# Batch 1's end in two token halves: roots on ScalarE, both scalings on VectorE, and a last feed-forward tile taken whole in f32

## What was changed

For batch 1's end only: (a) the last GELU tile is one f32 pass of ScalarE per half, with no rounded copy and no subtraction; TensorE multiplies it as f32 with the unrounded weights. (b) The output sums run half by half: all k of half 0, then all k of half 1, then the transposes. (c) VectorE scales both halves; ScalarE's scaling goes. (d) Statistics and aggregates are taken half by half; ScalarE computes sqrt(var + eps) of each half, after a dummy square root behind the last GELU, and VectorE takes the reciprocals behind the statistics of both halves. (e) Half 0 is normalised by ScalarE (Identity with scale and bias) and added by GpSimd; half 1 is normalised (two tiles) and then added (two tiles) by VectorE. SyncE stores half 0, then half 1.

```diff
@@ stores
-                sp.wait_ge(out_ready, n + 1)
+                if n == 2:
+                    sp.wait_ge(out_added, 1)
+                else:
+                    sp.wait_ge(out_ready, min(n + 1, 3))
                 sp.dma_start(out[b][:, tiles], x_sb[:, b, tiles]).then_inc(out_stored, 16)
@@ gpsimd
             inverse_root("out0")
-            inverse_root("out1")
+            half = TILES // 2
+            pool.wait_ge(out_normed, 1)
+            for t in range(half):
+                last = nc.gpsimd.tensor_tensor(x_sb[:, 1, t, :], y[:, t, :], x_sb[:, 1, t, :], ALU.add)
+            last.then_inc(out_added, 1)
@@ tensor: out_sums(b, k, low, halves=None)
-                for n, (bank, t0, t1) in enumerate(OUT_BANKS[b]):
-                    pe.wait_ge(gelu_lo, (2 * b + 1) * KT + k + 1 + (n if b and k == KT - 1 else 0))
-                    last = passes(...)
+                for n in range(len(OUT_BANKS[b])) if halves is None else halves:
+                    if b and k == KT - 1:
+                        pe.wait_ge(gelu_done, 4 * KT + n)
+                        last = nc.tensor.matmul(banks[:, bank, 0:(t1 - t0) * P], ffn_f32[:, cols],
+                                                gelu_f(4 * KT - 1)[:, tokens], start=False, stop=True)
+                    else:
+                        pe.wait_ge(gelu_lo, (2 * b + 1) * KT + k + 1)
+                        last = passes(...)
@@ tensor: the end
-                for k in range(KT):
-                    out_sums(1, k, low)
+                for n in range(len(OUT_BANKS[1])):
+                    for k in range(KT):
+                        out_sums(1, k, low, (n,))
                 turn_out(1)
@@ scalar
-                    nc.scalar.activation(h2_hi[:, o, tokens], bank, ACT.Gelu, scale=scale)
                     act.wait_ge(gelu_lo, n - 1)
                     nc.scalar.activation(gelu_f(n)[:, tokens], bank, ACT.Gelu, scale=scale).then_inc(gelu_done, 1)
...
+            act.wait_ge(eps_made, 1)
+            nc.scalar.activation(std[:, TILES:], eps_col[:], ACT.Sqrt)
+            for n, (_, t0, t1) in enumerate(OUT_BANKS[1]):
+                act.wait_ge(ln_mean, LAST_NORM + n + 1)
+                nc.scalar.activation(std[:, t0:t1], meanvar[:, t0:t1, 1], ACT.Sqrt, bias=eps_col[:]).then_inc(std_made, 1)
             bank, t0, t1 = OUT_BANKS[1][0]
-            act.wait_ge(out_full, 2)
-            nc.scalar.activation(oT[:, t0 * P:t1 * P], banks[:, bank, 0:(t1 - t0) * P], ACT.Copy,
-                                 scale=scales[:, 4 * KT:]).then_inc(y_scaled_act, 1)
+            act.wait_ge(half_scaled, 1)
+            for t in range(t0, t1):
+                last = nc.scalar.activation(y[:, t, :], banks[:, bank, (t - t0) * P:(t - t0 + 1) * P], ACT.Identity,
+                                            scale=rstd[:, t:t + 1], bias=veps[:, t:t + 1])
+            last.then_inc(out_normed, 1)
@@ vector
-            gelu_low_last()
             scale_out(1)                             # now a scaling of 256 columns for each half
-            norm_out(1)
-            scale_and_add("out1", 1, 2, out_ready)
+            for n, (_, t0, t1) in enumerate(OUT_BANKS[1]):
+                dve.wait_ge(out_turned, n + 2)
+                for t in range(t0, t1):
+                    last = nc.vector.bn_stats(stats[:, t, :], out_rows(1, t))
+                last.then_inc(ln_stats, 1)
+                dve.wait_ge(ln_stats, LAST_NORM + n + 1)
+                for t in range(t0, t1):
+                    last = nc.vector.bn_aggr(meanvar[:, t, :], stats[:, t, :])
+                last.then_inc(ln_mean, 1)
+            half = TILES // 2
+            for n in range(2):
+                rows = slice(n * half, (n + 1) * half)
+                dve.wait_ge(std_made, n + 1)
+                nc.vector.reciprocal(rstd[:, rows], std[:, rows]).then_inc(std_inverse, 1)
+                dve.wait_ge(std_inverse, n + 1)
+                if n == 0:
+                    nc.vector.scalar_tensor_tensor(out=veps[:, rows], in0=meanvar[:, rows, 0], scalar=-1.0, in1=rstd[:, rows],
+                                                   op0=ALU.mult, op1=ALU.mult).then_inc(half_scaled, 1)
+            for t in range(half, TILES):
+                last = nc.vector.tensor_scalar(y[:, t, :], out_rows(1, t), meanvar[:, t, 0:1], rstd[:, t:t + 1],
+                                               ALU.subtract, ALU.mult)
+            last.then_inc(last_normed, 1)
+            dve.wait_ge(last_normed, 1)
+            for t in range(half, TILES):
+                last = nc.vector.tensor_tensor(x_sb[:, 1, t, :], y[:, t, :], x_sb[:, 1, t, :], ALU.add)
+            last.then_inc(out_ready, 1)
```

More of the change, by code:

```diff
@@ L107 @@
 W_CUT = W_ALL // W_PIECES
-NORMS = ("in0", "in1", "y0", "ffn0", "y1", "ffn1", "out0", "out1")
+NORMS = ("in0", "in1", "y0", "ffn0", "y1", "ffn1", "out0")
+LAST_NORM = len(NORMS)
 NORMED = ("in1", "ffn0", "ffn1")
@@ L221, in build @@
         rstd = sb("rstd", [P, TILES])
+        std = sb("std", [P, TILES + 1])
+        eps_col = sb("eps_col", [P, 1])
         rstd_in = sb("rstd_in", [P, BATCHES, TILES])
@@ L279, in build @@
         centred = sem("centred")
+        eps_made = sem("eps_made")
+        std_made = sem("std_made")
+        std_inverse = sem("std_inverse")
+        out_normed = sem("out_normed")
+        out_added = sem("out_added")
         f_full = [sem(f"f_full{r}") for r in range(len(F_BANKS))]
@@ L314, in build @@
         y_scaled = sem("y_scaled")
-        y_scaled_act = sem("y_scaled_act")
+        half_scaled = sem("half_scaled")
+        last_normed = sem("last_normed")
         out_turned = sem("out_turned")
@@ L816, in hidden_last, with out_sums @@
                     last.then_inc(hidden_full, 1)
-            def out_sums(b, k, low):
+            def out_sums(b, k, low, halves=None):
                 if k == 0 and b:
@@ L826, in out_sums @@
                 cols = slice(W_AT["w3"] + k * D, W_AT["w3"] + (k + 1) * D)
-                for n, (bank, t0, t1) in enumerate(OUT_BANKS[b]):
-                    pe.wait_ge(gelu_lo, (2 * b + 1) * KT + k + 1 + (n if b and k == KT - 1 else 0))
+                for n in range(len(OUT_BANKS[b])) if halves is None else halves:
+                    bank, t0, t1 = OUT_BANKS[b][n]
                     tokens = slice(t0 * P, t1 * P)
-                    last = passes(banks[:, bank, 0:(t1 - t0) * P], cols, h2_hi[:, k, tokens], h2_lo[:, k, tokens],
-                                  k == 0, k == KT - 1, low)
+                    if b and k == KT - 1:
[4 more added lines that the diff above has]
+                        pe.wait_ge(gelu_lo, (2 * b + 1) * KT + k + 1)
+                        last = passes(banks[:, bank, 0:(t1 - t0) * P], cols, h2_hi[:, k, tokens], h2_lo[:, k, tokens],
+                                      k == 0, k == KT - 1, low)
                     if k == KT - 1:
@@ L838, in turn_out @@
                 for n, (bank, t0, t1) in enumerate(OUT_BANKS[b]):
[L839 to L843, removed]
+                    pe.wait_ge(y_scaled, b + n + 1)
                     for t in range(t0, t1):
@@ L1163, in _ @@
             nc.vector.memset(all_ones[:], 1.0).then_inc(ones_made, 1)
+            nc.vector.memset(eps_col[:], EPS).then_inc(eps_made, 1)
             nc.vector.memset(head_mask[:], 0.0).then_inc(mask_cleared, 1)
@@ L1356, in gelu_low @@
                                         ALU.subtract).then_inc(gelu_lo, 1)
[L1358 to L1364, removed]
             def centre(source):
@@ L1383, in scale_out @@
             def scale_out(b):
[L1385 to L1388, removed]
+                for n, (bank, t0, t1) in enumerate(OUT_BANKS[b]):
+                    dve.wait_ge(out_full, b + n + 1)
+                    nc.vector.tensor_scalar(oT[:, t0 * P:t1 * P], banks[:, bank, 0:(t1 - t0) * P], scales[:, 4 * KT:], None,
+                                            ALU.mult).then_inc(y_scaled, 1)
             def out_rows(b, t):
@@ L1396, in norm_out @@
             def norm_out(b):
[L1397 to L1400, removed]
+                dve.wait_ge(out_turned, 1)
+                for t in range(TILES):
+                    last = nc.vector.bn_stats(stats[:, t, :], out_rows(b, t))
                 last.then_inc(ln_stats, 1)
```

## The program it belongs to

```python
x = x + layernorm(attention(layernorm(x)))           # x: 16 batches, 512 tokens, 128 features; 16 heads, rotary, causal
h = silu((x' @ w1.T) * s1) * ((x' @ w2.T) * s2)      # x' = layernorm(x); w1, w2: 512x128, entries -1, 0, 1
h = gelu((h @ h1.T) * t1)                            # h1: 512x512, exact GELU
h = gelu((h @ h2.T) * t2)                            # h2: 512x512
x = x + layernorm((h @ w3.T) * s3)                   # w3: 128x512; eps 1e-5, no gain or bias
```

## The kernel as it stood

| what | value |
|---|---|
| median of 3 runs (lowest, highest) | 168.1 us (167.64, 168.59) |
| the profiled execution: time, span of its slowest core | 167.44 us, 165.5 us |
| spans of the 8 cores; granted TensorE clock | 163.9 to 165.5 us; 0.971 to 0.977 |
| busy: PE, DVE, ACT, POOL | 89%, 75%, 71%, 47% |
| first half-wide output sum (256 columns) starts, last one starts | 155.60, 157.40 us; one starts each 0.12 us |
| subtraction for the low part of GELU tile 2 ends | 155.93 us |
| scaling (DVE), transposes (PE) start | 157.72, 158.01 us |
| statistics of 4 tiles; their aggregates; eps added; rows centred start | 158.49, 159.41, 159.82, 159.90 us |
| statistics of 4 tiles; aggregates of 4; centring of 4 | 0.89, 0.38, 1.12 us |
| inverse root on POOL | 160.07 us, takes 1.01 us |
| residual added, start; end | 161.19, 162.33 us |

### One profiled run, no edit

The page is one execution under the profiler, slowest core; times in us unless marked ns, Lnnn a source line. Parts: engine busy times, 40 slices in busy tenths (PEclk is TensorE's granted clock), DMA queues, the critical chain, the costliest instruction groups (busy, mean ns, idle before and its releaser), DMA issues.

```text
span 165.5 us, 2893 instructions; the slowest of 8 cores (163.9 to 165.5 us)
## 1 busy us (share of the span) xinstructions
PE 147.1 (89%) x900; PEld 102.7 (62%) x900; DVE 123.5 (75%) x468; ACT 117.9 (71%) x244; POOL 77.1 (47%) x119
## 2 busy tenths in 40 slices
PE   7998984899889999999999997999999999999920
PEld 6477652785555676675574653475588767788910
DVE  5477979477997898897867977749569539467872
ACT  4757869678869989889797476585555497874810
POOL 7408996697970514233053953517662470302020
PEclk9999999659999999999999999999999999999996
DMA  4798020200207152523320000000000000000102
GB/s 124 215 298 281 5 69 0 63 2 0 63 4 207 33 178 63 169 54 80 116 63 2 4 0 0 0 0 4 0 0 0 0 0 4 0 2 0 63 4 67
DMA packets 4242, 9.26 MB, mean 56 GB/s; under 512 B 897, under 2 KB 2178, under 8 KB 4226
## 3 DMA queue, kind: packets, MB, share of 16 engines
q1 hardware_dynamic: 3218, 5.78, 12.3%
q0 software_dynamic: 576, 2.88, 5.6%
q10 hardware_dynamic: 432, 0.39, 0.9%
HBM read 6.69 MB, written 0.52 MB: 44 GB/s over the span
## 4 chain that ended last, share of the span: by engine, by line
PE 57%; DVE 16%; ACT 11%; issue 8%; POOL 4%; POOLq 1%; DVEq 0%; ACTq 0%
PE banks L681 11%; PE banks L719 8%; PE banks L697 8%; PE banks L752 7%; PE banks L753 6%; PE banks L581 5%; DVE banks L1266 5%; PE banks L617 3%; DVE work L1323 2%; PE banks L569 2%; DVE work L1320 2%; PE banks L575 1%; DVE qrows_all L1328 1%; POOL rstd L403 1%; ACT work L983 1%
## 5 line engine op out<-in xcount | busy, mean ns | idle before, releaser
L1266 DVE CUSTOM_DVE_ANT_0 banks<-banks,later 128x128 f32<-128x128 f32 (+3 forms) x128 | 59.5, 515 | 11.1 <-PE banks L681 10.7
L924 ACT ACTIVATE probs<-banks 128x512 f32<-128x512 f32 (+1 forms) x88 | 45.8, 561 | 6.9 <-PE banks L697 6.5
L681 PE MATMUL banks<-alone_all,qT_all 128*128 128x512 f32 (+1 forms) x88 | 40.6, 465 | 2.2 <-DVE rowmax L1266 1.9
L526 POOL TENSOR_SCALAR_AFFINE_SELECT probs<-probs 128x512 f32<-128x512 f32 x32 | 20.2, 637 | 36.9 <-ACT probs L924 36.8
L697 PE MATMUL banks<-qT_exp,alone_all 128*128 128x128 f32 (+3 forms) x128 | 35.6, 338 | 0.9 <-issue 0.7
L681 PEld LDWEIGHTS banks<-alone_all,qT_all 128*128 128x128 f32 x88 | 17.5, 200 | 18.5 <-DVE rowmax L1266 12.1
L697 PEld LDWEIGHTS banks<-qT_exp,alone_all 128*128 128x128 f32 x128 | 23.6, 202 | 4.4 <-issue 1.9
L719 PE MATMUL banks<-probs,v_sb 128*32 128x128 f32 (+3 forms) x256 | 22.2, 441 | 0.7 <-DVE o_tok L1294 0.4
L1266 DVE DVE_READ_ACCUMULATOR2_ANT rowmax<- 128x1 f32 x128 | 17.7, 138 | 0.0
L403 POOL TENSOR_TENSOR rstd<-veps,neg_half 128x4 f32<-128x4 f32 x6 | 6.5, 1078 | 22.0 <-DVE veps L1189 22.0
L753 PE MATMUL banks<-alone_all,w_hi 128*128 128x512 f32 (+1 forms) x48 | 16.3, 354 | 0.0
(11 more groups left out here) (145 smaller groups left out, 276.6 us busy)
## 6 DMA issues: line engine op xcount, KB each, us to landing
ffn_f<-ffn_w SPq DMA_DIRECT2D x4, 704.0 KB, 8.5
w_hi<-ffn_w POOLq DMA_DIRECT2D x4, 704.0 KB, 5.1
alone_all<-kT_flat SPq DMA_DIRECT2D x28, 64.0 KB, 2.0
out<-x_sb SPq DMA_DIRECT2D x4, 128.0 KB, 2.0
x_sb<-x SPq DMA_DIRECT2D x1, 256.0 KB, 3.0
wqkv<-qkv_w ACTq DMA_DIRECT2D x1, 192.0 KB, 2.9
x_sb<-x ACTq DMA_DIRECT2D x1, 128.0 KB, 2.2
x_sb<-x SPq DMA_DIRECT2D x1, 128.0 KB, 2.9
```

Of the source, the lines that this page charges most:

```text
L526: nc.gpsimd.affine_select(out=diag, in_=diag, compare_op=ALU.is_ge, fill=0.0, base=0, pattern=[[0, PER], [1, P]], channel_multiplier=-1).t ...
L681: nc.tensor.matmul(banks[:, BANK_S + n % SRING, 0:len(heads) * nk], qT_max[:, u % 2, qt * P:nk], kT[:, u % KRING, heads[0]:heads[-1] + 1, ...
L924: nc.scalar.activation(probs[:, kt, heads[0]:heads[-1] + 1, 0:nq], banks[:, BANK_E + n % ERING, 0:len(heads) * nq].rearrange("p (h n) -> p ...
L1266: last = nc.vector.tensor_tensor_reduce(score, score, later[:, (TILES - 1 - qt) * P:], 1.0, MASKED, ALU.add, ALU.max, rowmax[:, b, qt, hea ...
```

## Measured

About level: a run takes 0.50% more time than it did.

The changed kernel takes 168.78 us (median of 15 runs, 168.18 to 169.07), the kernel before, run beside it, 167.89 us (15 runs, 167.26 to 168.71). The ratio is 1.0050 with a 95% interval of 1.0034 to 1.0067: slower by half a per cent, 0.84 us of 168 (the ratio less one, times 168 us). In some executions of the experiments the cores of one die showed a lower granted clock and the time was 4 to 12 us longer; all ratios leave these out, the medians do not.

What follows compares the result with a forecast made beforehand. TensorE bounds until 157.40 us, then one chain through VectorE, TensorE, GpSimd and VectorE, then the store. TensorE's +0.4 us and VectorE's 0.6 us earlier finish, with half 0's detour, left about -0.1 us: 168.0 us, range 167.3 to 168.8.

Steps and rivals of the forecast that it cites:

- The store ends the span: Kernel's end: the last store, issued near 162.3 us against 162.4 us before, ends the span; about -0.1 us in all.
- TensorE's part: Last GELU tile: f32 matmul costs 0.43 us against 0.24 us for two rounded passes; +0.4 us over both halves.
- VectorE's part: Batch 1's end: VectorE finishes half 1 near 161.7 us, 0.6 us earlier than before.
- the four tile operations of half 1: VectorE's last work on half 1: four tile operations at 0.28 us each, ending near 161.7 us.
- Half 0's detour: Half 0 over ScalarE (two at 0.36 us) and GpSimd (two at 0.45 us), to about 161.9 us.
- the queue: Last stores: half 0's store stands ahead of half 1's in one queue, at 0.34 us per issue.
- The rival of a table load: Half 0's chain: Identity needing another table adds a 1.28 us load, time 169.3 us; slower by over 0.5% given 0.12.

## Looking back

### Why the prediction was wrong

It forecast no change that shows (168.0 us, about -0.1 us by its sum); measured were +0.5% and 168.78 us, and the ratio's interval leaves no room for "no change". Its forecast of when the last store is issued was nearly right, in part by luck. It failed in what it took as unchanged on both sides of the chain: everything ahead of the end, and the time from the last store's issue to the span's end. In this part "the mark" is the start of the first 256-column pass of the last hidden tile, which both kernels have; times behind it are means of 8 cores.

**The main cause: the data moved, not the work.** The change allocates two small tiles in the middle of the buffers, which puts the feed-forward weights, and every buffer behind them, 64 bytes higher. From then on a 512-column pass of TensorE starts 0.233 us behind the one before instead of 0.227 us, and the feed-forward stretch of batch 1, of which the diff does not touch a line, takes 28.07 us instead of 27.64 us, on every core. With the two tiles alone added to the kernel before, unused, the stretch took 28.07 us and the kernel 1.0021 times the time before (1.0002 to 1.0039). With the same tiles allocated last in the changed kernel the stretch took 27.64 us and the ratio fell from 1.0050 to 1.0003 (0.9977 to 1.0029). The prediction took everything ahead of the end as unchanged. That is the step that failed most.

How much of the loss it is, can be bounded by the mean span over all cores and all runs (8 cores times 10 to 48 runs): 164.96 us before, 165.28 us with the unused tiles, 165.20 us for the changed kernel with the tiles last, 165.69 us for the changed kernel. So the address makes 0.32 us (165.28 less 164.96) to 0.49 us (165.69 less 165.20) of the 0.73 us, two fifths to two thirds of it, and the new end 0.24 to 0.41 us. Each of the four differences is uncertain by about 0.2 us (twice its standard error over the runs is 0.21 to 0.28 us), so the smallest, 0.24 us, is not clear of noise.

**"The store ends the span" was taken as a constant.** The prediction compared the issues of the last store, 162.3 us against 162.4 us, and stopped there. The issue is indeed where it was (8.66 us behind the mark in both), but the span's end is 3.64 us behind it instead of 3.31 us (12.30 and 11.97 less 8.66), in one profile of each. What lies in that time is known. Behind its last transposes TensorE takes a branch, whose record lasts 3.3 to 3.8 us; about 1 us after its start a first fetch of instructions runs, and 2.1 to 2.5 us after the end of that one a second, 16 KB on one DMA engine. On 14 of 16 cores 8 to 26 KB of the stores start only when the second fetch ends, and the span ends 1.6 to 2.2 us behind it. In the changed kernel the scaled second half, for which TensorE waits last, comes later, the first fetch starts at 5.87 us instead of 5.51 us and the second at 9.21 us instead of 8.74 us. That the fetches cost stores time is shown: with one wait added on TensorE in the kernel before, which moved them to 8.3 and 11.6 us and nothing else ahead of the stores, the kernel took 0.9970 times the time before (0.9952 to 0.9989). That the program doesn't need the second fetch itself is shown too: without the last stores the span ended 8.90 us behind the mark, before that fetch was over.

That the later fetch makes the remaining 0.24 to 0.41 us is not shown, and that cause stays open. No run moved the fetch by itself in the changed kernel, and one run speaks against a fixed price: with the two tiles allocated last the first fetch started at 5.87 us as well (the second at 9.02 us), but the span ended 3.36 us behind the last store's issue, hardly later than the 3.31 us of before. Part of the rest is the issue of the last store: it came at 8.66 us, against 8.48 us in the kernel before with the unused tiles, and at 8.72 us with the tiles last, against 8.66 us before.

The Trainium skill ("Runtime: NRT & Kernel Launch", section on instruction fetch mechanics) says that each sequencer fetches its program in blocks of 16 KiB over its own DMA queue, mostly hidden, and that a taken branch to code outside the blocks at hand must wait for a fetch. The trace agrees with the block (packets of 0.02 MB in the instruction queue) and with the wait (3.5 us for this branch against 0.09 us for the other record of its line); here it costs TensorE nothing that anyone waits for, but it is not hidden from the stores.

**TensorE's part was right in size.** The prediction gave the two records of an f32 matmul 0.43 us together, as an estimate; in the changed kernel the next TensorE instruction starts 0.43 us behind the f32 matmul (157.99 to 158.42 us). It put the scaling of half 1 0.4 us later; VectorE starts it 4.36 us behind the mark, against 3.98 us in the kernel with only the tiles moved. What the prediction didn't see is that the order by halves has a price of its own: with the rounded passes put back, the order kept and the tiles where the change has them, the scaling starts at 4.18 us, 0.20 us behind those 3.98 us, since half 0's rounded passes then wait for VectorE's subtraction. So the f32 matmul in this order costs 0.18 us.

**VectorE's part was over-estimated.** It was to end 0.6 us earlier. It ended 0.22 us earlier (8.64 to 8.41 us behind the mark), and 0.17 us earlier with the two tiles allocated last, where the passes have their old pace. The mis-sized term is the four tile operations of half 1, taken as 0.28 us each: the two normalisations took 0.73 us, the two adds 0.90 us, 1.63 us in place of 1.12 us. The adds run while GpSimd does its two (0.91 us), and take 0.45 us each where the fused operation of before took 1.14 us for four tiles; whether that is the operation or the neighbour, no run tells.

**Half 0's detour and the queue were right.** Half 0 was to be ready 8.2 us behind the mark (161.9 us less the mark's 153.69 us in the kernel before); GpSimd's adds end at 8.26 us. The stores are issued from 162.56 us on, 0.38 us apart where 0.34 us were taken. So VectorE's gain never reached the last store, as forecast, and by luck its mis-sized term did no harm either: its add ends at 8.41 us, the last store could not be issued before 8.66 us.

**The rival of a table load did not happen.** The one load at the end (1.28 us) starts at 156.78 us, behind the last GELU, and has ended 1.8 us before the first root is wanted (159.83 us); no second load stands before the Identity.

### What to carry to other kernels

When a small buffer is added to a tuned kernel, allocate it behind the big ones, and compare the distance between two passes in a stretch that the change does not touch: 6 ns on each pass made two fifths to two thirds of this half per cent. The last stores share their DMA engines with the fetching of instructions; when an engine's program has a branch at its end, it pays to look at when that engine gets there. One wait that let TensorE reach its branch later made the kernel before 0.3% faster.

### What the runs showed of the hardware that was not expected

- The address of the weights changes TensorE's pace. With the weights 64 bytes higher, 512-column fp32r passes start 0.233 us instead of 0.227 us apart, and 256-column passes got closer: 0.114 us in the changed kernel, 0.120 us before (means over one core's passes). These passes read nothing else that moved. Why is open, as is the part of each moved buffer: the weights were not moved by themselves. The Trainium skill ("TensorE: Matmul & The Clock Gate", section on what each phase of a matmul is for) says that weights are loaded through a read port of their own, so that loading does not slow the running matmul; in this case moving the weights and the buffers behind them set the distance between two passes, and here the measurement decides. No run tells whether the loading or something else pays.
- The fetch of instructions follows TensorE's branch, and the branch follows its last wait, not the end of its work. The fetch starts 0.93 to 0.99 us behind the start of the branch's record (means of all nine profiled kernels): eight more transposes (0.87 us) left it at 5.57 us behind the mark, a wait until VectorE had centred the rows (about 7.3 us) moved it to 8.32 us. The record itself takes 3.2 to 3.8 us in all of them.
- A single 16 KB packet of instructions holds its DMA engine for 0.9 to 1.8 us when stores run beside it, and for 0.9 to 1.3 us in the kernel without the last stores.
- The time from the last store's issue to the span's end varies more from core to core than all the rest of the program's end: 11.6 to 13.0 us behind the mark in the changed kernel, while VectorE's last add varies by 0.01 us. The cores where the second fetch ends later end later, in each of the seven profiled kernels in which it falls among the last stores; with the fetch moved behind them, the ends lie between 11.4 and 11.8 us.
